# A bidirectional scan on one Trainium2 core: a state split between VectorE and GpSimd, decays in PSUM, text rows on another queue

## Chip, core, metric

One core of one Trainium2 (trn2) chip. The metric is the device time of one execution in microseconds (us), the median of three runs. All arithmetic of the stages discussed is fp32.

## What is computed

An image is cut into patches and embedded (64 tokens a picture), 77 text rows are appended, and the 16 x 141 tokens of width 192 go through a layer norm, a Mamba block in both directions, and a routed feed-forward of eight experts (top two). The Mamba block, per direction:

```python
xz = jnp.einsum('bld,ed->ble', x, in_w)
u, z = jnp.split(xz, 2, axis=-1)
...
dA = jnp.exp(jnp.einsum('bld,dn->bldn', delta, A))
dBu = jnp.einsum('bld,bln,bld->bldn', delta, Bm, u)
def step(h, inp):
    dA_t, dBu_t, C_t = inp
    h = dA_t * h + dBu_t
    y = jnp.einsum('bdn,bn->bd', h, C_t)
    return (h, y)
...
y = ys.transpose(1, 0, 2) + u * Dskip
y = y * jax.nn.silu(z)
return jnp.einsum('bld,od->blo', y, out_w)
```

There are 384 inner channels, 16 states n, and `A` is negative.

## The kernel before, in words

The program is written engine by engine (SP and the DMA queues, ACT = ScalarE, PE = TensorE, DVE = VectorE, POOL = GpSimd), with semaphores between them; each engine takes its instructions in the order of the code.

**Opening.** Eight tiles of patches are embedded on PE (L681), DVE takes their statistics (L1043, L1045), ACT the square root (`root`, L410), DVE normalises and the rows go by DMA into `h` (L296). ACT's queue first issues the identity and the three loads of text rows into `h` (L401 to L406); `root` stands behind them. The statistics of the first six tiles of `h` (L1063) wait for text rows and embedded rows; transposes, projections, convolution and softplus of the first pass follow, then the first scan. SP issues the weights of both directions ahead of the first store of embedded rows.

**Scan loop.** Eight passes `it` (four groups of four batches, two directions), of twelve steps `k` each (batch `b = k // 3`, channel block `m = k % 3`). The first two and the last two passes are written out, the four between run as two rounds of a loop. The row length is 16 states x 141 times = 2256. In a step:

- ACT: `decay` (L493) writes the 16 decays of 140 elements into `dA` (SBUF, two buffers), then some work for the next pass (copies out of PSUM, SiLU, softplus, taps of the convolution).
- DVE: `scan` (L1125) over 2256 elements into `X` (SBUF, three buffers), reading `dA` and the increments `inc` in PSUM; then small work, `mult_b` (L1114: increments of the next step, delta*u times the B rows in `bc`), and `mult_c` (L1137: states 14 and 15 of `X` times the C rows). In single steps also `conv` (k = 2, three instructions, L1103), `softplus_add` and `softplus_mult` (k = 9, L1147, L1153), `finish` (L1155: gate times the sum, after each batch) and `add_out` (L1163).
- POOL: `mult_c` (L1434) for states 0 to 13 of `X`, 1974 elements, once DVE's share is done.
- PE: `sum_states` (L766) of step k-2 adds 16 states with the identity as weights (first those of DVE, then those of POOL), plus the skip term; before and after it stand projections, convolution and output projection of the neighbouring passes.
- SP: `load_chunk` (L315) reloads B and C rows of a batch, two transfers of 1128 KB, into one of two halves of `bc`, once its last readers are through.

A scan may overwrite `X` only when PE has summed the step three back. `inc` takes five banks of PSUM (L190), the sum a sixth (`py`). At k = 1 PE makes the third projection of u for the next pass ahead of the sum. The first pass has an order of its own (`first_steps`, `first_inputs`). In the last pass statistics, normalisation and the router (L795, L810, L819) fill the place of the next pass's work, and at its last step DVE takes 10 of the 16 states of `mult_c`.

**Tail.** Routing tables, then 43 tiles of 128 rows through the experts, with gathers and scatters on POOL (L1413, L1425).

## Time and profile before

| what | us |
|---|---|
| runs of the kernel before | 1246.83, 1247.35, 1248.16 (median 1247.35) |
| the profiled execution, its own time | 1249.47 |
| its span, first to last instruction | 1247.7 |
| busy in the span: PE, DVE, ACT, POOL | 1036.7, 1022.0, 779.7, 560.8 |
| first scan starts; last scan starts | 92.87; 952.26 |
| from softplus_mult of the first pass to that of the seventh | 638.75 |

In rows a group reads: line, engine, operation, output <- inputs with shapes, count | busy us, mean ns of one | idle time of the engine before them and what ended it. A timeline row reads: start, length (us), engine, line, operation, [idle before <- what ended it]. A windows row reads: window, length, then busy us (x count) of PE, PEld (weight loads), DVE, ACT, POOL, the granted clock, the DMA share, GB/s. Neighbours on an engine overlap by up to 0.1 us.

### The profile page before, as it was taken

The numbers are of one execution on the slowest core, as the hardware profiler recorded it, in microseconds if no ns is written. First come the engines' busy times: TensorE is split into PE (matmuls) and PEld (weight loads), VectorE is DVE, ScalarE is ACT, GpSimd is POOL, SyncE is SP. The second block draws the span as 40 slices with busy tenths as digits, with TensorE's granted clock in tenths as the row PEclk, the third lists the DMA queues.
The fourth block names the chain that finished last, engine by engine and source line by source line (L and its number), as shares of the span: only waits on it lengthen the run. The fifth ranks groups of instructions, "written<-read, shape, count | busy, mean of one in ns | idle before, by whom it ended". The sixth has DMA issues, their size and how long they took to land. (4 is left out here: it accounts for less than half of the span.)

```text
span 1247.7 us, 18512 instructions
## 1 busy us (share of the span) xinstructions
PE 1036.7 (83%) x6422; PEld 936.0 (75%) x6422; DVE 1022.0 (82%) x1024; ACT 779.7 (62%) x2092; POOL 560.8 (45%) x189
## 2 busy tenths in 40 slices
PE   4769888887978988789898978966799529999996
PEld 4646677876967887687787878766688429999996
DVE  1678999989989999988999999899985675556553
ACT  0377997699769769767977985995463103333332
POOL 0003554544444554544545455453543045666664
PEclk8866988998988998898899889987789659999998
DMA  7140232222331223322222322222242832232232
GB/s 207 45 154 1 97 129 75 75 77 82 102 118 75 75 75 103 124 75 78 75 75 87 127 86 75 77 75 75 84 140 63 245 87 34 39 44 40 40 43 28
DMA packets 40450, 106.20 MB, mean 85 GB/s; under 512 B 9394, under 2 KB 27785, under 8 KB 32185
## 3 DMA queue, kind: packets, MB, share of 16 engines
q1 hardware_dynamic: 30718, 95.60, 23.4%
q0 software_dynamic: 8256, 8.64, 5.0%
q10 hardware_dynamic: 1403, 1.01, 0.3%
q8 instruction: 43, 0.70, 0.2%
q14 instruction: 30, 0.25, 0.1%
HBM read 96.01 MB, written 8.44 MB: 84 GB/s over the span
## 5 line engine op out<-in xcount | busy, mean ns | idle before, releaser
L1441 POOL TENSOR_TENSOR work<-work 128x1974 f32<-128x1974 f32 x96 | 417.9, 4353 | 542.5 <-DVE work L1142 542.5
L1135 DVE TENSOR_TENSOR_SCAN work<-work,px 128x2256 f32<-128x2256 f32 x96 | 465.4, 4848 | 26.1 <-ACT work L502 22.6
L502 ACT ACTIVATE work<-acts,negA 128x140 f32<-128x140 f32 x1536 | 474.0, 399 | 19.1 <-DVE work L1135 18.8
L780 PE MATMUL px<-work,ident 128*128 128x141 f32 x2672 | 369.7, 299 | 3.9 <-POOL work L1441 3.9
L780 PEld LDWEIGHTS px<-work,ident 128*128 128x128 f32 x2672 | 363.4, 206 | 4.9 <-POOL work L1441 4.3
L1122 DVE TENSOR_TENSOR px<-acts,work 128x2256 f32<-128x2256 f32 x96 | 241.2, 2512 | 3.0
L693 PE MATMUL pg<-xT,work 96*128 (+1 forms) x368 | 119.2, 476 | 41.3 <-ACT upad L422 16.9
L693 PEld LDWEIGHTS pg<-xT,work 96*128 96x128 f32 x368 | 77.3, 220 | 67.5 <-issue 48.9
L1425 POOL DMA_INDIRECT out<-acts,xp_w x43 | 88.6, 2060 | 75.1 <-DMA out<-acts,xp_w 56.4
L647 ACT ACTIVATE acts<-pg,acts 128x128 f32<-128x128 f32 x132 | 38.9, 365 | 102.5 <-PE pg L986 102.5
L977 PE MATMUL px<-acts 128*128 128x192 f32 x516 | 93.1, 330 | 0.0
L773 PEld LDWEIGHTS px<-acts,diagD 128*128 128x128 f32 x192 | 39.8, 228 | 59.8 <-DVE acts L1160 46.9
L977 PEld LDWEIGHTS px<-acts 128*128 128x128 f32 x516 | 81.6, 190 | 3.3 <-ACT acts L647 0.3
L773 PE MATMUL px<-acts,diagD 128*128 128x141 f32 x192 | 50.1, 349 | 40.7 <-DVE acts L1160 40.7
L761 PE MATMUL pg<-out_w,acts 128*94 128x192 f32 x276 | 59.6, 381 | 27.9 <-DVE h L1169 27.9
L777 PE MATMUL px<-work,ident 128*128 128x141 f32 x400 | 79.0, 331 | 0.0
L647 ACT ACTIVATE acts<-px,acts 128x128 f32<-128x128 f32 x126 | 37.2, 365 | 65.7 <-PE px L986 65.7
L761 PEld LDWEIGHTS pg<-out_w,acts 128*94 128x94 f32 x276 | 52.5, 194 | 32.1 <-DVE h L1169 29.4
L1351 DVE COPY acts<-work 96x1536 f32 x43 | 41.1, 956 | 39.8 <-DVE acts L1376 38.5
L777 PEld LDWEIGHTS px<-work,ident 128*128 128x128 f32 x400 | 69.3, 233 | 0.0
L986 PE MATMUL pg<-acts 96*128 96x128 f32 x528 | 64.6, 280 | 0.5 <-DVE acts L1367 0.5
L986 PEld LDWEIGHTS pg<-acts 96*128 96x128 f32 x528 | 63.8, 197 | 0.9 <-DVE acts L1367 0.9
(162 smaller groups left out, 1110.9 us busy)
## 6 DMA issues: line engine op xcount, KB each, us to landing
work<-bc_rows SPq DMA_DIRECT2D x64, 1128.0 KB, 8.4
work<-in_W2b SPq DMA_DIRECT2D x8, 579.0 KB, 10.5
work<-in_W1T SPq DMA_DIRECT2D x8, 576.0 KB, 9.9
work<-in_patches SPq DMA_DIRECT2D x1, 2304.0 KB, 17.3
out<-h SPq DMA_DIRECT2D x1, 1440.0 KB
normalised<-acts SPq DMA_DIRECT2D x2, 480.0 KB
work<-in_patches SPq DMA_DIRECT2D x1, 768.0 KB, 8.6
work<-in_b SPq DMA_DIRECT2D x8, 96.0 KB, 11.8
```

What stands on the lines that cost most here:

```text
L502: last = nc.scalar.activation(rows[:, n, t0:t1], delta[:, s, m, b * L + t0:b * L + t1], ACT.Exp, scale=negA[:, d, m, n:n + 1])
L693: last = nc.tensor.matmul(dst[:, half, 0:HG], in_w[0:KD, d, c, 128 * m:128 * (m + 1)], xT[0:KD, c, bass.ds(g * GT + half * HG, HG)], start ...
L761: last = nc.tensor.matmul(dst[0:TP, o // 2, D * (o % 2):D * (o % 2) + D], us[:, d, m, TP * j:TP * (j + 1)], out_w[:, d, m, :], start=(m == ...
L773: nc.tensor.matmul(dst, diagD[:, d, m, :], us[:, d, m, b * L:(b + 1) * L], start=(m == 0), stop=False, skip_group_check=True)
L777: nc.tensor.matmul(dst, ident[:, :], X[:, k % 3, n * L:(n + 1) * L], start=False, stop=False, skip_group_check=True)
L780: end = nc.tensor.matmul(dst, ident[:, :], X[:, k % 3, n * L:(n + 1) * L], start=False, stop=(n == cm - 1), skip_group_check=True)
L977: last = nc.tensor.matmul(px[:, 2 + s % 2, 0:D], mid[:, s % 2, f, :], w2[s % 2][:, D * f:D * (f + 1)], start=(f == 0), stop=(f == FM - 1))
L986: last = nc.tensor.matmul(pair[s % 2][:, 2 * f // FM, ST * (f % (FM // 2)):ST * (f % (FM // 2) + 1)], w1[s % 2][0:KD, c, 128 * f:128 * (f ...
L1122: nc.vector.tensor_tensor(by_state(inc), du[:, s, m, b * L:(b + 1) * L].unsqueeze(1).to_broadcast([128, NS, L]), by_state(bc[:, b % 2, 0, ...
L1135: nc.vector.tensor_tensor_scan(x, dec, add, 0.0, ALU.mult, ALU.add).then_inc(scan_d, 1)
L1425: pool.indirect_dma_start(out, bass.IndirectOffsetOnAxis(to_now[:, s:s + 1], 0), ye[:, s], None, compute_op=ALU.add).then_inc(ye_st[s], 16)
L1441: nc.gpsimd.tensor_tensor(x, x, bc[:, b % 2, 1, 0:o], ALU.mult).then_inc(hc_pool, 1)
```

## The change

States 0 to 6 (`NP` = 7, 987 elements) and 7 to 15 (1269 elements) are now treated apart.

- **DVE** has two scans a step: `scan_pool_states` (decays `dA_p` in PSUM, increments `inc_p` in SBUF) and `scan_own_states` (decays in SBUF, increments in PSUM). Between them it copies 141 elements of delta*u into PSUM (`copy_drive`), and `mult_b` reads that copy, so that one of its operands lies in PSUM; it covers 9 states. DVE's `mult_c` remains only at the very last step. `add_out` of part 0 moves from step 4 to step 3, behind `mult_b`.
- **POOL** multiplies by C for all 16 states, in two instructions, and by B for states 0 to 6 of the step two ahead (`mult_b`, into `inc_p`, two buffers). It is released by `scan_p` and `scan_d`.
- **ACT** writes nine decays, then, once the previous step's first scan is through, seven into `dA_p`, of which there is one buffer.
- **PE** waits for both parts of POOL within the sum. The third u projection stands behind the sum. The first pass uses the order of the others; its second and third z projections move ahead of the loop.
- **SP, queues**: the text rows are issued from POOL's queue, not ACT's; the backward weights are issued behind the first store of embedded rows; `load_chunk` waits for DVE's increments and POOL's products.

```diff
-        dA = dAf.rearrange("p (s n) -> p s n", s=2)
+        dA = dAf[:, 0:2 * DW].rearrange("p (s n) -> p s n", s=2)
+        inc_p = dAf[:, 2 * DW:].rearrange("p (s n) -> p s n", s=2)
...
-        inc = px[:, 0:5, :].rearrange("p a n -> p (a n)")[:, 0:CW]
+        inc = px[:, 0:3, :].rearrange("p a n -> p (a n)")[:, 0:DW]
+        drive = px[:, 2, DW - 2 * 512:DW - 2 * 512 + L]
+        dA_p = px[:, 3:5, :].rearrange("p a n -> p (a n)")[:, 0:PW]
...
+            load_weights(0, "f")
+            store_embedded(0, 0, 2)
+            load_weights(1, "b")
+            store_embedded(1, 2, ET)
...
+                for n in range(NP, NS):
+                    last = nc.scalar.activation(rows[:, n - NP, t0:t1], step, ACT.Exp, scale=negA[:, d, m, n:n + 1])
                 last.then_inc(dA_rdy, 1)
...
+                    act.wait_ge(scan_p, KI * it + k)
+                rows = by_state(dA_p)
+                for n in range(NP):
+                    last = nc.scalar.activation(rows[:, n, t0:t1], step, ACT.Exp, scale=negA[:, d, m, n:n + 1])
+                last.then_inc(dAp_rdy, 1)
...
-                if k == 1 and not late:
+                if k == 1 and late:
                     proj_u(*n, 2)
...
+                nc.vector.tensor_copy(drive, du[:, s, m, b * L:(b + 1) * L]).then_inc(drive_cp, 1)
...
+                nc.vector.tensor_tensor(by_state(inc), drive.unsqueeze(1).to_broadcast([128, NS - NP, L]),
+                                        by_state(bc[:, b % 2, 0, PW:]), ALU.mult).then_inc(dbu_d, 1)
...
+            def scan_pool_states(it, d, k):
+
+                need(dve, y_mm, KI * it + k - 2)
+                dve.wait_ge(bp_d, KI * it + k + 1)
+                dve.wait_ge(dAp_rdy, KI * it + k + 1)
+                scan_part(X[:, k % 3, 0:PW], dA_p, inc_p[:, k % 2, :], d).then_inc(scan_p, 1)
...
+            txt = a["txt"]
+            with nc.allow_non_contiguous_dma(reason="rows of 768 bytes"):
+                pool.dma_start(h[64:94, 0::3, :], txt[0::2, 0:30, :].rearrange("b t d -> t b d")).then_inc(ld_txt, 16)
...
+                need(pool, scan_p, KI * it + k - 1)
+                nc.gpsimd.tensor_tensor(by_state(inc_p[:, k % 2, :]), du[:, s, m, b * L:(b + 1) * L].unsqueeze(1).to_broadcast([128, NP, L]),
+                                        by_state(bc[:, b % 2, 0, 0:PW]), ALU.mult).then_inc(bp_d, 1)
...
+                        pool.wait_ge(scan_p, KI * it + k + 1)
+                        mult_c(k, slice(0, PW)).then_inc(hc_p, 1)
+                        if k + 2 < KI:
+                            mult_b(it, d, k + 2)
+                        elif more:
+                            mult_b(it + 1, 1 - d, k + 2 - KI)
+                        if not final(k, not more):
+                            pool.wait_ge(scan_d, KI * it + k + 1)
+                            mult_c(k, slice(PW, CW)).then_inc(hc_pool, 1)
```

On DVE, steps 9 and 10 of the first pass, before (L1135 the scan, L1147 and L1153 the softplus, L1122 `mult_b`, L1142 `mult_c`, L1160 `finish`):

```order
L1135 SCALAR_TENSOR_TENSOR work<-work,px 128x2256
L1147 SCALAR_TENSOR_TENSOR acts<-acts 128x1692
L1122 TENSOR_TENSOR px<-acts,work 128x2256
L1153 TENSOR_TENSOR acts<-acts 128x1692
L1142 TENSOR_TENSOR work<-work 128x282
L1135 SCALAR_TENSOR_TENSOR work<-work,px 128x2256
L1160 TENSOR_TENSOR acts<-px,acts 128x3x141
```

and now (L1117 both scans, L1101 `copy_drive`, L1143 and L1149 the softplus, L1110 `mult_b`, L1156 `finish`):

```order
L1117 SCALAR_TENSOR_TENSOR work<-px,work 128x987
L1101 COPY px<-acts 128x141
L1117 SCALAR_TENSOR_TENSOR work<-work,px 128x1269
L1143 SCALAR_TENSOR_TENSOR acts<-acts 128x1692
L1110 TENSOR_TENSOR px<-px,work 128x1269
L1149 TENSOR_TENSOR acts<-acts 128x1692
L1117 SCALAR_TENSOR_TENSOR work<-px,work 128x987
```

Each scan is now two, with the copy between them; the softplus instructions keep their places and both their operands in `acts` (SBUF).

On POOL the opening and the first steps of the loop are now (L1414 to L1416 the text rows, L1454 `mult_b`, L1460 `mult_c`):

```order
L1414 DMA h<-in_txt 30x8x192
L1415 DMA h<-in_txt 47x8x192
L1416 DMA h<-in_txt 77x8x192
L1454 TENSOR_TENSOR work<-acts,work 128x987 x2
L1460 TENSOR_TENSOR work<-work 128x987
L1454 TENSOR_TENSOR work<-acts,work 128x987
L1460 TENSOR_TENSOR work<-work 128x1269
```

The last three rows are one step and repeat; before, POOL's loop held one `L1441 TENSOR_TENSOR work<-work 128x1974` a step.

## Rows read from the trace of the kernel before

**Rows 1.** Windows: the first of six middle passes, and their sum and mean.
```profile
181.24:287.48 106.24, 91.22 (x550) 81.50 (x549) 100.68 (x51) 84.86 (x225) 52.60 (x12) 0.90 0.26 89
...
sum 638.75, PE 547.44 PEld 487.69 DVE 604.08 ACT 509.27 POOL 315.40; mean PE 91.24 PEld 81.28 DVE 100.68 ACT 84.88 POOL 52.57
```

**Rows 2.** Groups by form, DVE, 300 to 800 us: count, busy us, mean ns.
```profile
L1135 DVE TENSOR_TENSOR_SCAN work<-work,px 128x2256 f32<-128x2256 f32 x57 | 276.3, 4848 | 12.1 <-ACT work L502 12.1
...
L1122 DVE TENSOR_TENSOR px<-acts,work 128x2256 f32<-128x2256 f32 x56 | 140.7, 2512 | 1.7
...
L1142 DVE TENSOR_TENSOR work<-work 128x282 f32<-128x282 f32 x56 | 24.9, 446 | 0.0
...
L1103 DVE SCALAR_TENSOR_TENSOR acts<-upad,conv_w,acts 128x564 f32<-128x564 f32 x15 | 12.1, 804 | 0.4
...
L1153 DVE TENSOR_TENSOR acts<-acts 128x1692 f32<-128x1692 f32 x4 | 7.7, 1916 | 0.0
L1147 DVE SCALAR_TENSOR_TENSOR acts<-acts 128x1692 f32<-128x1692 f32 x4 | 7.6, 1898 | 0.0
```

**Rows 3.** Timeline of DVE: start us, us; two scans in neighbouring steps.
```profile
411.27 4.85 DVE L1135 TENSOR_TENSOR_SCAN work<-work,px 128x2256 f32<-128x2256 f32 x1
...
418.94 4.85 DVE L1135 TENSOR_TENSOR_SCAN work<-work,px 128x2256 f32<-128x2256 f32 x1
```

**Rows 4.** Groups by form, DVE, whole span: a copy of one element.
```profile
L1355 DVE COPY xp_w<-acts 128x1 f32 x43 | 6.2, 143 | 2.2 <-DMA acts<-normalised,xp_w 2.2
```

**Rows 5.** Groups by form, POOL, whole span: the same multiply, two sizes.
```profile
L1441 POOL TENSOR_TENSOR work<-work 128x1974 f32<-128x1974 f32 x95 | 415.9, 4378 | 540.4 <-DVE work L1142 540.4
...
L1441 POOL TENSOR_TENSOR work<-work 128x846 f32<-128x846 f32 x1 | 2.0, 1975 | 2.0 <-DVE work L1142 2.0
```

**Rows 6.** Timeline of DVE around 1003 us: multiplies with both operands in SBUF.
```profile
1002.60 0.69 DVE L1325 TENSOR_TENSOR acts<-acts,upad 94x516 bf16<-94x516 bf16 x1
1003.21 1.75 DVE L1323 TENSOR_TENSOR xT<-acts,upad 94x1536 bf16<-94x1536 bf16 x1
1004.87 2.40 DVE L1325 TENSOR_TENSOR acts<-acts,upad 94x516 bf16<-94x516 bf16 x1
```

**Rows 7.** Timeline of POOL, same stretch.
```profile
1003.36 3.35 POOL L247 TENSOR_TENSOR acts<-acts 94x1032 bf16<-94x1032 bf16 x1 [42.54 <-DVE acts L1325]
```

**Rows 8.** Timeline of ACT and its DMA queue, first 33 us.
```profile
2.20 29.39 ACTq L406 DMA_DIRECT2D h<-in_txt  x1
...
32.91 0.20 ACT L410 ACTIVATE rstd<-rstd 128x2 f32<-128x2 f32 x1
```

**Rows 9.** Timeline of DVE, first 41 us.
```profile
18.99 0.17 DVE L1032 TENSOR_SCALAR rstd<-lnt 128x2 f32<-128x2 f32 x1
33.15 0.17 DVE L1037 RECIPROCAL rstd<-rstd 128x2 f32<-128x2 f32 x1 [13.98 <-ACT rstd L410]
...
40.56 1.65 DVE L1063 BATCH_NORM_STATS2 stats<-h 94x6 f32<-94x192 f32 x6
```

**Rows 10.** Timeline of PE, first 30 us: embedding tiles 2 and 3.
```profile
21.25 4.21 PE L681 MATMUL pg<-work 128*128 128x192 f32 x12 [4.26 <-DMA work<-in_patches]
```

**Rows 11.** Groups by form, POOL: issue of a gather of 128 rows.
```profile
L1413 POOL DMA_INDIRECT acts<-normalised,xp_w x43 | 44.0, 1024 | 19.5 <-issue 12.5 <-DVE xp_w L1358 5.5 <-DVE xp_w L1363 1.5
```

**Rows 12.** Timeline of ACT, middle pass: sixteen decays of one step.
```profile
429.73 4.93 ACT L502 ACTIVATE work<-acts,negA 128x140 f32<-128x140 f32 x16
```

**Rows 13.** Timeline of PE, middle pass: start of one sum, of the matmuls behind.
```profile
428.90 0.40 PE L773 MATMUL px<-acts,diagD 128*128 128x141 f32 x2
...
433.00 3.97 PE L726 MATMUL pg<-upad,diag_conv 128*128 128x282 f32 x16
```

**Rows 14.** Line 318, loads of B and C rows: issue to landing.
```profile
DMA to landing us min/median/max: 6.2/8.4/14.2
```

**Rows 15.** Timeline of PE, last pass: the router in two neighbouring steps.
```profile
906.19 2.06 PE L810 MATMUL pg<-xT,acts 96*96 96x282 f32 x8
...
916.53 2.06 PE L810 MATMUL pg<-xT,acts 96*96 96x282 f32 x8
```

204 lines of the change are left out of this document (96 added, 108 removed).

## Prediction

> **What bounds the kernel now.** I read the windows over the six middle passes first, then the groups by form of the scan loop, then the timelines of each engine. The six middle passes take 638.75 us, 106.5 each, and DVE is busy 100.7 of them; PE 91.2, ACT 84.9, POOL 52.6 [rows 1]. DVE holds the loop and POOL is half idle. A bare step, from one scan to the next, is 7.67 us [rows 3]: a scan of 4.85, an increment product of 2.51 and a C product of 0.45 [rows 2], less 0.14 in overlaps. In the opening the reader is to see one gap: DVE has the first variances at 19.16 us and goes on at 33.15, since ACT's queue is held for 29.39 us by the third load of text rows and takes the root only at 32.91 [rows 8, 9].
>
> **DVE's step.** The C product goes (-0.45). The increment product falls from 2256 to 1269 elements: with a fixed part of about 0.14 [rows 4] it is 0.14 + 2.37 x 1269/2256 = 1.47 us. The two scans have the old elements and one fixed part more, 4.99. The copy of 141 elements is 0.14 + 141 x 1.05 ns = 0.29. Sum 6.75, less overlaps about 6.5: 1.17 saved a step, 14 a pass, and DVE's 100.7 become 86.6. Bounds: 0 to 0.3 us for the copy, whose like the trace does not show.
>
> **POOL's step.** Its multiply took 4.378 us for 1974 elements and 1.975 for 846 [rows 5]: 2.13 ns an element and 0.17 fixed. Now it has 987, 987 and 1269: 2.28 + 2.28 + 2.88 = 7.43 us, 89.2 a pass against 52.6. So POOL becomes the longest engine. The new increment product reads an operand that repeats. The nearest row with repeated operands is a bf16 multiply of 1032 elements in 3.35 us [rows 7], 3.25 ns an element, part of it waiting (below). So 987 elements cost between 2.28 and 3.2 us; I take 2.28, the rows of the same type and engine load, and keep the upper end for the range.
>
> **Two-operand work on both engines.** The row that decides: DVE's multiply of 516 elements takes 0.69 us while POOL is idle and 2.40 us when POOL is in its multiply; it ends at 1007.27, 0.56 after POOL's ends at 1006.71, as if it had only started then [rows 6, 7]. So a DVE instruction with both operands in SBUF does not run beside a POOL multiply. The scan, with one operand in PSUM, ran at 4.85 us beside POOL throughout [rows 2, 3]. The change keeps its scans, its `mult_b` and `finish` at one SBUF operand; what remains with two are the convolution (3 x 0.80) and the softplus (1.90 + 1.92), 6.2 us a pass [rows 2]. Before, POOL was always idle there; now it is nearly never. POOL loses these 6.2: 95.4 a pass. DVE loses the rest of a POOL instruction (half of about 2.5 on average) ahead of either softplus instruction and the first tap, and nearly a whole one ahead of the two other taps, which each follow a semaphore: 3 x 1.25 + 2 x 2.5 = 8.8, so DVE comes to 95.4 too. Were the exclusion absent, the pass would come to POOL's 89.2 and the stalls of the next paragraph: the first rival.
>
> **A pass, stepped.** With these durations, decays of 4.93 us in sixteen [rows 12] and sums of 4.10 us [rows 13], POOL starves once a pass. ACT's third copy of u now stands behind PE's last sum of the pass before, so ACT cannot run ahead; the decays of step 2 come about 11 us into the pass, DVE's convolution (with its waits) ends some 10 us after its second scan there, and scan 3 reaches POOL 3 to 4 us late. Afterwards DVE gains 0.9 a step on POOL, ACT's lumps (silu, softplus) are absorbed because `X` has three buffers, and the new single buffer of decays in PSUM costs nothing: seven decays, 2.2 us, fit into the 4.3 between two first scans. The B and C rows are reloaded once POOL has done a batch, and POOL needs them 9.7 us later (one step and one product); landing takes 8.4, at most 14.2 [rows 14]: 0.5 to 1 a pass. Sum: 95.4 + 3.6 = **99.0** a pass, six passes 594, so **-45** against 638.75.
>
> **Other terms.** Opening: with the text rows off ACT, the root comes at 19.4 and the first rows are normalised by 21.7. PE's embedding tiles 2 and 3 start at 21.25, when their patches land [rows 10], 4.21 and 2.5 us, tile 4 by 30.0; DVE takes 0.9 more, so the statistics that stood at 40.56 [rows 9] come at 31, -9.6. The text rows now compete with the patches; 1232 rows at 1.02 us for 128 [rows 11] are 9.9 us of issue on an idle POOL, early enough. I take **-8**, with -9.6 and +3 as ends. All behind it (weights, convolution, softplus) moves along; the backward weights are issued behind five stores but are wanted only after 45 us. "SBUF — State Buffer" of the Trainium skill, section "SBUF: two separate sides", speaks against this move: descriptors of a DMA issued from GpSimd are not written while VectorE is in a mode that takes both ports. DVE is idle most of these 20 us, so by that rule too I would leave the sum as it is; no row here shows such a load. First pass: nine steps at 1.17 give -10.5, the waits for POOL at the convolution and softplus give back 6 or more, **-3** (ends -10 and +4). Last pass: eight steps up to the router save 9; from there the router and the sums on PE set a pitch of 10.34 us [rows 15] which nothing here touches; **-8** (ends -12 and 0). The tail is unchanged; the experts' weights have time to land.
>
> Sum: -8 - 3 - 45 - 8 = -64. The profiled execution was 1249.47, 1.8 over its span and 2.1 over the median, so 1185.5 on its scale and **1183** on that of the runs.
>
> **Rivals.**
> (A) No mutual exclusion worth the name, or POOL instructions overlap their fixed parts: 92.5 a pass, six passes -84, opening -8, first -6, last -10: 1139. For it: the row that shows exclusion is bf16 work and one place, three times over. Against it: the end times fit to 0.6 us.
> (B) The engines are all near 95 and couple worse than my stepping says: PE was busy 91.2 at a granted clock of 0.90 [rows 1], and each idle stretch is followed by half-speed work; a pass of 103.5. Six passes -18, opening -8, last -4: 1217.
> (C) Slower: POOL's increment product costs the upper 3.2 us. A step is then 8.35, a pass 100.2 + 6.2 + 3.6 = 110, six passes +21; opening -8, first pass 0, last -4: 1256. It decides from 108.5 us a pass, or 3.1 us for that product. For it: it is the one POOL instruction that the trace lacks. The "GPSIMD Engine Reference" of the Trainium skill, section "Performance pitfalls for Q7 kernels", has a cost of its kind (about 102 cycles for each read command that does not pipeline); seven blocks of one operand would be an estimate of 0.6 us, 2.9 in all and 106 a pass. That alone would stay faster than before.
> (D) The change doesn't do what it says: the text rows arrive late from POOL's queue and the opening gains nothing or loses 3: 1191 to 1194, a variant of the forecast.
>
> **Chances.** Forecast with (D), 1165 to 1200: 0.48. (A) 0.20. (B) 0.26. (C) 0.06. The range leaves out the far half of (A), and (C) with the top of (B), from 104.5 us a pass on: 1140 to 1223. The measurement tells 0.2% from no change, 2.5 us. Faster by more than that 0.93, the same 0.01, slower 0.06.
>
> **What would show it.** Right: POOL over 90% busy in the middle passes with rows of 2.3, 2.3 and 2.9 us; DVE's convolution and softplus at 2 to 4 us an instruction instead of 0.8 and 1.9, its scans and `mult_b` unstretched; a window of 99 us for a middle pass; DVE's statistics of `h` at 31 to 33 us. Wrong: softplus at 1.9 us beside a busy POOL (A); a product with B of 3 us on POOL (C); POOL idle over 8 us a pass, waiting for scans that wait for PE or ACT (B); PE's clock below 0.88.

## The result and the profile after

The changed kernel takes **1229.28 us** (median of 4 runs, 1227.47 to 1234.96), the kernel before took 1247.24 beside it (1246.83 to 1248.16): a ratio of 0.9863, 95% interval 0.9828 to 0.9898. It is faster by 18 us, where 64 were forecast, and lies above the range. The profiled execution is one of 1227.47 us with a span of 1225.4.

Windows over the six middle passes, from the multiplication delta*u (L1149) of one pass to that of the next; columns as in [rows 1]: length, then busy us of PE, its weight load, DVE, ACT and POOL, granted clock, DMA share, GB/s. Two of the six, and the sum:

```profile
173.04:277.68 104.64, 90.32 (x563) 80.73 (x561) 92.79 (x64) 85.08 (x225) 87.77 (x37) 0.93 0.27 93
277.68:381.18 103.50, 88.05 (x537) 78.67 (x537) 92.81 (x64) 85.00 (x225) 87.77 (x37) 0.92 0.26 90
...
sum 624.61, PE 532.21 PEld 475.18 DVE 556.82 ACT 510.17 POOL 526.43; mean PE 88.70 PEld 79.20 DVE 92.80 ACT 85.03 POOL 87.74
```

The reader is to see that no engine is full any more: before, DVE was busy 100.7 of 106.5 us [rows 1]; now the longest is at 92.8 of 104.1, and POOL, which the forecast took for the bound, is idle for 16 us a pass. The six passes fell by 14.1 us. The same window took 625.0 us in two experiments below that leave this loop as it is (e4, e9), so its length repeats within 0.4 us.

Groups by form, DVE and then POOL, 173.04 to 797.65 us: count, busy us, mean ns, idle time ahead and what ended it.

```profile
L1117 DVE TENSOR_TENSOR_SCAN work<-work,px 128x1269 f32<-128x1269 f32 x72 | 200.2, 2781 | 0.0
L1117 DVE TENSOR_TENSOR_SCAN work<-px,work 128x987 f32<-128x987 f32 x72 | 158.8, 2205 | 44.5 <-ACT px L514 44.5
L1110 DVE TENSOR_TENSOR px<-px,work 128x1269 f32<-128x1269 f32 x73 | 108.1, 1481 | 3.4
L1082 DVE SCALAR_TENSOR_TENSOR acts<-upad,conv_w,acts 128x564 f32<-128x564 f32 x18 | 30.6, 1701 | 0.4
L1101 DVE COPY px<-acts 128x141 f32<-128x141 f32 x72 | 20.5, 284 | 0.0
L1143 DVE SCALAR_TENSOR_TENSOR acts<-acts 128x1692 f32<-128x1692 f32 x6 | 20.2, 3361 | 0.0
L1149 DVE TENSOR_TENSOR acts<-acts 128x1692 f32<-128x1692 f32 x6 | 19.3, 3215 | 0.0
L1156 DVE TENSOR_TENSOR acts<-px,acts 128x423 f32<-128x423 f32 x24 | 13.9, 577 | 19.5 <-PE px L775 19.5
```

```profile
L1460 POOL TENSOR_TENSOR work<-work 128x1269 f32<-128x1269 f32 x73 | 222.2, 3044 | 0.0
L1460 POOL TENSOR_TENSOR work<-work 128x987 f32<-128x987 f32 x72 | 164.2, 2281 | 95.0 <-DVE work L1117 94.8
L1454 POOL TENSOR_TENSOR work<-acts,work 128x987 f32<-128x987 f32 x72 | 151.9, 2109 | 3.2 <-DMA work<-bc_rows 3.1
```

DVE's pieces cost what they were put at: copy 0.28 us, product with B 1.48, scans 2.21 + 2.78. The operations with both operands in SBUF are stretched: convolution 0.80 to 1.70 us, softplus 1.90 to 3.36 and 1.92 to 3.22, against [rows 2]. That is (18 x 0.90 + 6 x 1.46 + 6 x 1.30)/6 = 5.5 us a pass; 92.8 - 5.5 = 87.3 is DVE's work without it.

The waits of the same stretch: us in total, times, longest.

```profile
POOL work L1460 <- DVE work L1117: 94.8, 46, 4.5
...
PE px L767 <- DVE acts L1156: 53.7, 12, 6.1
ACT px L514 <- DVE work L1117: 49.4, 18, 4.3
DVE work L1117 <- ACT px L514: 44.5, 30, 3.6
ACT acts L481 <- PE pg L745: 20.6, 11, 2.7
ACT upad L425 <- PE pg L688: 20.1, 7, 3.7
DVE acts L1156 <- PE px L775: 19.5, 6, 4.4
```

Before, DVE waited for the same two engines, over the window 181 to 820 us, the six passes of then:

```profile
DVE acts L1160 <- PE px L780: 17.6, 12, 4.6
DVE work L1135 <- ACT work L502: 14.6, 6, 2.5
```

These views tell most. DVE's busy time fell by 47.3 us over six passes, and its waits rose from 32.2 to 64.0. Every engine waits for the next one: POOL for DVE's scans, DVE for ACT's decays in PSUM (L514) and at `finish` (L1156) for PE's sums, ACT for DVE and PE, PE for `finish`. So the passes are no longer read from a busy time, but step by step. From the starts of the first scan of each step (as in [rows 3]) comes the mean pitch of the twelve steps of a middle pass, in us; a wait ahead of a scan counts in the step before. Step 2 holds the convolution, step 9 the softplus, steps 1, 4, 7 and 10 a `finish`; the first `add_out`, 0.94 us, has moved from step 4 to step 3:

```
step            10     11      0      1      2      3      4      5      6      7      8      9     sum
before        8.03   7.76   7.67  10.25  10.14   7.67   8.89  10.50   7.68   8.95   7.74  11.19  106.46
after         6.89   7.53   7.94  10.06  11.71   7.46   6.90   6.85   7.47  10.25   8.20  12.84  104.10
```

Step 10 shows what was promised for every step: 1.14 us less. Steps 3 and 4, taken together, and 5 get it too (5 also loses a wait for ACT, 2.45 us). Steps 2 and 9 have grown by 1.6 each, by exclusion. Steps 11, 0, 1, 6, 7 and 8 came to between -0.2 and +1.3 instead of -1.14: they hold waits.

Elsewhere: the first scan starts at 88.31 us (92.87 before), from there to the multiplication delta*u at 173.04 (181.24) it is 84.73 (88.37), and from the last one of the window above to the end it is 427.75 (427.7). So -4.6 - 3.6 - 14.1 + 0 = -22.3 between the two spans (1247.7 and 1225.4); between the medians it is 18, since the profiled execution of before was above its median and that of after was the shortest of its runs.

Opening: PE's third tile, ACT's root and DVE's statistics of `h` in the timelines of these engines, and the larger load of patches in the list of DMA issues (KB, us to landing; 17.3 before).

```profile
27.18 4.12 PE L676 MATMUL pg<-work 128*128 128x192 f32 x12 [11.59 <-DMA work<-in_patches]
```

```profile
17.80 0.20 ACT L413 ACTIVATE rstd<-rstd 128x2 f32<-128x2 f32 x1 [15.30 <-DVE rstd L1011]
```

```profile
36.37 1.65 DVE L1042 BATCH_NORM_STATS2 stats<-h 94x6 f32<-94x192 f32 x6 [0.37 <-DMA h<-work]
```

```profile
work<-in_patches SPq DMA_DIRECT2D x1, 2304.0 KB, 23.4
```

ACT's root comes 15 us earlier than in [rows 8], but the patches land 6 us later, and the tile that stood at 21.25 [rows 10] starts at 27.18. The statistics win 4.2 us [rows 9], not 9.6.

Last pass, timeline of DVE: the normalisation, eighteen instructions on 94 rows of `h` each, 5.30 us together before the change (L1174 there).

```profile
840.38 9.24 DVE L1170 TENSOR_SCALAR acts<-h,mean,rstd 94x192 f32<-94x192 f32 x18
```

### The profile page after: what moved, and what is told of

It reads as the page before. It is cut to its first block and busy times, and to the rows that moved or that the text cites. A ratio compares the mean times of both kernels' runs of the same rounds, so it can differ in the third digit from the quotient of the medians.

```text
span 1225.4 us, 18966 instructions
## 1 busy us (share of the span) xinstructions
PE 1010.3 (82%) x6422; PEld 914.7 (75%) x6422; DVE 957.8 (78%) x1129; ACT 780.7 (64%) x2092; POOL 843.4 (69%) x383
## 5 line engine op out<-in xcount | busy, mean ns | idle before, releaser
L1460 POOL TENSOR_TENSOR work<-work 128x987 f32<-128x987 f32 (+1 forms) x191 | 503.1, 2641 | 148.9 <-DVE work L1117 148.7
L775 PE MATMUL px<-work,ident 128*128 128x141 f32 x3072 | 429.2, 302 | 0.0
L506 ACT ACTIVATE work<-acts,negA 128x140 f32<-128x140 f32 x864 | 271.0, 399 | 5.9 <-DVE work L1117 5.6
L1117 DVE TENSOR_TENSOR_SCAN work<-work,px 128x1269 f32<-128x1269 f32 x96 | 267.0, 2781 | 0.0
L1117 DVE TENSOR_TENSOR_SCAN work<-px,work 128x987 f32<-128x987 f32 x96 | 211.7, 2205 | 68.2 <-ACT px L514 57.7
L1454 POOL TENSOR_TENSOR work<-acts,work 128x987 f32<-128x987 f32 x96 | 202.4, 2108 | 81.2 <-DVE acts L1149 78.0
L514 ACT ACTIVATE px<-acts,negA 128x140 f32<-128x140 f32 x672 | 209.3, 362 | 66.7 <-DVE work L1117 66.3
L1110 DVE TENSOR_TENSOR px<-px,work 128x1269 f32<-128x1269 f32 x96 | 142.2, 1481 | 4.8
L1437 POOL DMA_INDIRECT out<-acts,xp_w x43 | 87.3, 2029 | 76.1 <-DMA out<-acts,xp_w 49.5
L688 PE MATMUL pg<-xT,work 96*128 (+1 forms) x360 | 105.2, 439 | 27.7 <-ACT acts L462 16.7
L688 PEld LDWEIGHTS pg<-xT,work 96*128 96x128 f32 x360 | 70.3, 205 | 48.1 <-issue 32.2
L642 ACT ACTIVATE acts<-pg,acts 128x128 f32<-128x128 f32 x132 | 38.9, 366 | 102.4 <-PE pg L965 102.4
L721 PE MATMUL pg<-upad,diag_conv 128*128 128x282 f32 x240 | 62.5, 414 | 5.4 <-ACT upad L425 5.4
## 6 DMA issues: line engine op xcount, KB each, us to landing
work<-in_W2b SPq DMA_DIRECT2D x8, 579.0 KB, 10.6
work<-in_patches SPq DMA_DIRECT2D x1, 2304.0 KB, 23.4
```

The lines of the kernel that those rows point to most:

```text
L506: last = nc.scalar.activation(rows[:, n - NP, t0:t1], step, ACT.Exp, scale=negA[:, d, m, n:n + 1])
L514: last = nc.scalar.activation(rows[:, n, t0:t1], step, ACT.Exp, scale=negA[:, d, m, n:n + 1])
L688: last = nc.tensor.matmul(dst[:, half, 0:HG], in_w[0:KD, d, c, 128 * m:128 * (m + 1)], xT[0:KD, c, bass.ds(g * GT + half * HG, HG)], start ...
L775: end = nc.tensor.matmul(dst, ident[:, :], X[:, k % 3, n * L:(n + 1) * L], start=False, stop=(n == NS - 1), skip_group_check=True)
L1110: nc.vector.tensor_tensor(by_state(inc), drive.unsqueeze(1).to_broadcast([128, NS - NP, L]), by_state(bc[:, b % 2, 0, PW:]), ALU.mult).the ...
L1117: return nc.vector.tensor_tensor_scan(x, dec, add, 0.0, ALU.mult, ALU.add)
```

## The experiments

All start from the changed kernel; medians stand against its 1229.28 us, ratios against the kernel before, with their intervals. "Six passes" is the window of the six middle passes in the profiled execution, 624.6 us after the change. Line numbers in rows of an experiment are those of its own kernel.

### e1_u3: the third u projection ahead of the sum again

```diff
-                if k == 1 and late:
+                if k == 1 and not late:
                     proj_u(*n, 2)
```

> The third u projection of the next pass stands ahead of the sum again, as before the change. The changed kernel took 1229.3 us and its six middle passes 624.6. Theory A (DVE waits 7.4 us a pass for the seven decays in PSUM because ScalarE comes late out of its copies and SiLUs): the wait at step 2, 3.6 us, shrinks by 2 to 4 us, but the sum of the last step comes 2 us later and finish waits for it: passes of 102 to 104, 1217 to 1228 us. Theory B (TensorE is the engine that ties the pass): any order of the same matmuls gives the same pass within 0.5 us, 1227 to 1232.

Measured: 1239.89 us (1230.7 to 1249.1 in 10 runs), 0.994 [0.9907, 0.9974]; six passes 633.9. DVE's waits for decays fell from 44.5 to 29.5 us, its waits for the sum rose from 19.5 to 43.1. So the new place of the projection is worth 10.6 us beside the rest of the change. The cost isn't steady: the runs spread over 18 us, and of the six passes in the profile two show how it comes and goes (columns as above).

```profile
286.66:392.46 105.80, 90.68 (x550) 80.60 (x550) 92.94 (x64) 85.08 (x225) 87.72 (x37) 0.90 0.25 88
392.46:495.02 102.56, 87.39 (x550) 77.80 (x550) 92.90 (x64) 84.99 (x225) 87.78 (x37) 0.93 0.27 92
```

The pass of 102.56 us, at a granted clock of 0.93, is shorter than any of the changed kernel; the other five took 105.6 to 108.4. Whether the clock makes the waits or the waits the clock, these rows don't tell.

### e2_silu_late: SiLU of z in step 3 of its own pass

```diff
                     copy_z(it + 1, e, 2)
-                    silu_z(it + 1, e)
...
+                        if k == 3:
+                            silu_z(it, d)
```

> SiLU of z moves on ScalarE from step 11 of the pass before to step 3 of its own pass; nothing is added or removed. Theory A: steps 0 and 1 lose their waits for decays (0.8 and 2.4 us a pass), the one of step 2, which stands behind TensorE's third projection, stays: 2 to 3 us a pass, 624.6 to about 608, total 1212 to 1218. Theory B (TensorE, or the products on GpSimd, tie the pass): unchanged within 3 us of 1229.

Measured: 1228.69 us (4 runs), 0.9854 [0.9832, 0.9876]; six passes 624.5, waits for decays 46.0. Nothing moved: that lump of ACT's work is not what makes the decays late.

### e3_one_operand: no exclusion

```diff
-  nc.vector.scalar_tensor_tensor(dst, upad[:, m, :, o:o + L], conv_w[:, d, m, k:k + 1], dst, ALU.mult, ALU.add)
+  nc.vector.scalar_tensor_tensor(dst, upad[:, m, :, o:o + L], conv_w[:, d, m, k:k + 1],
+                                 drive.unsqueeze(1).to_broadcast([128, GB, L]), ALU.mult, ALU.max)
-  nc.vector.scalar_tensor_tensor(delta[:, s], du[:, s], 0.0, delta[:, s], ALU.max, ALU.add)
+  nc.vector.scalar_tensor_tensor(by_level(delta[:, s]), by_level(du[:, s]), 0.0, flat_level, ALU.max, ALU.add)
-  nc.vector.tensor_tensor(du[:, s], delta[:, s], us[:, s], ALU.mult)
+  nc.vector.tensor_tensor(by_level(du[:, s]), by_level(us[:, s]), flat_level, ALU.mult)
```

`flat_level` is 47 elements of a constant in PSUM, repeated 36 times. In step 4 DVE also waits for its own convolution before it overwrites `drive`.

> From the second pass on the convolution's third block and both softplus instructions of VectorE take one operand from PSUM instead of SBUF (other numbers, so the outputs of these steps are not the reference's; counts and sizes are kept). Theory C (mutual exclusion of two-operand work in SBUF): their times go back from 1.70 to 0.8 us (convolution) and from 3.36 and 3.21 to 1.9, 5.5 us a pass on VectorE; if VectorE's order of work ties the pass, 4 to 6 us a pass, 1195 to 1205 in all. Theory A: the waits for decays take up most of it, 0 to 2 us a pass, 1217 to 1229. If there is no exclusion, the instructions stay at 1.7 and 3.3 us.

Measured: 1184.23 us (1179.4 to 1188.3), 0.9512 [0.9486, 0.9539]; six passes 580.12, 96.7 each: four of 95.6 to 95.7 us at a granted clock of 0.98, one of 98.4 at 0.97 and one of 99.1 at 0.91. Two of its groups by form over those passes:

```profile
L1086 DVE SCALAR_TENSOR_TENSOR acts<-upad,conv_w,px 128x564 f32<-128x564 f32 x18 | 14.4, 799 | 0.4
...
L1167 DVE TENSOR_TENSOR acts<-acts,px 128x1692 f32<-128x1692 f32 x6 | 11.4, 1908 | 0.0
```

Same sizes, a POOL as busy (86.1 a pass; in the changed kernel 87.7, so its own share of the exclusion is 1.6), one operand moved to PSUM: 0.80 and 1.91 us, as before the change. The exclusion costs 44.5 us of six passes, 7.4 a pass, and some 45 of the whole. The stretched instructions are 5.5 of the 7.4; the rest is what waits behind them (ACT's waits for DVE fell from 49.4 to 19.7 us, DVE's at `finish` from 19.5 to 8.0, five of the six now 1.0 to 1.1). The waits for decays stayed at 44.4, and 96.7 is not the 92.5 that the first rival gave a pass without exclusion. Two causes, then, and this is one.

### e4_text_behind: the text rows wait for the patches

```diff
+            pool.wait_ge(ld_patch[1], 16)
             with nc.allow_non_contiguous_dma(reason="rows of 768 bytes"):
                 pool.dma_start(h[64:94, 0::3, :], ...
```

> GpSimd's queue issues the text rows only when the second lot of patches has landed. In the changed kernel that lot took 23.4 us to land instead of 17.3, and the six first tiles of h had their statistics at 36.4 us. If the text rows took the patches' share of the DMA engines, the patches land at 21 us as before the change, the statistics start at 30 to 32, and all behind them comes 4 to 6 us earlier: 1223 to 1226. If they land late for another reason, or the text rows then come too late (issue 4.7 us, landing under 10), no gain or a loss: 1229 to 1234.

Measured: 1236.24 us, 0.992 [0.9892, 0.9948]; six passes 624.98. The patches landed 13.0 us after issue instead of 23.4, but the text rows then came last:

```profile
41.43 1.65 DVE L1042 BATCH_NORM_STATS2 stats<-h 94x6 f32<-94x192 f32 x6 [17.70 <-DMA h<-in_txt]
```

The first scan was at 96.7 us. What the one transfer gains the other loses.

### e5_own_three_less and e6_psum_three_less: ACT lighter, in two ways

```diff
-                for n in range(NP, NS):
+                for n in range(NP, NS - 3):
```

and, in the other kernel,

```diff
-                for n in range(NP):
+                for n in range(NP - 3):
```

with the three rows set once to 0.5.

> Of the nine decays of VectorE's own states in SBUF, ScalarE computes six; the other three are a constant 0.5 (so this part of the computation is left out). ScalarE has 0.93 us a step less to do (3 x 0.31), 11.2 a pass; the decays in PSUM start that much earlier but still take seven exponentials from the release of their single buffer. Theory 'ScalarE's whole load' (it is late because its 85 us a pass come in lumps): the 44 us of VectorE's waits for decays in PSUM mostly go, six middle passes 624.6 -> about 590, and the same as in the run with three less in PSUM. Theory 'the single buffer' (seven exponentials behind the scan that frees it): the six passes fall by less than 10 us here. Theory 'neither' (GpSimd and exclusion set it): 620 to 625 here and in the next.

> Of the seven decays in PSUM ScalarE computes four; the other three are a constant 0.5 (this part of the computation is left out). Same 0.93 us a step less on ScalarE as in the run before, but here the chain from the release of the single buffer to the next scan is shorter too. Theory 'ScalarE's whole load': the same time as the run before, within 0.3%. Theory 'the single buffer': at least 10 us less than the run before, six middle passes about 590. Theory 'neither': 620 to 625.

Measured: 1213.31 us, 0.9744 [0.9724, 0.9764], six passes 607.4; and 1207.44, 0.9691 [0.966, 0.9722], six passes 613.2. The waits of DVE in the first of them, 172.23 to 779.66 us:

```profile
DVE work L1122 <- ACT px L515: 32.6, 22, 3.6
DVE acts L1161 <- PE px L776: 16.5, 6, 3.6
```

Neither theory holds as it was put. With 11 us a pass less on ACT a pass lost 2.9 and 1.9 us. In the profiled executions the kernel with the shorter chain behind the single buffer has the longer loop; by the medians it is 5.9 us the faster, where its theory asked for 10 or more (the profiled execution of the other, 1209.27 us, was its fastest by 4). That speaks against the latency of that buffer; e17 below tests it from another side. But part of ACT's work is on the path: steps 0, 6 and 8 fell by 0.7, 0.8 and 0.9 us (table below), just the 0.93 that was taken off, and steps 1 and 2 did not.

### e7_no_psum_copy: the product with B reads delta*u from SBUF

```diff
-  tensor_tensor(by_state(inc), drive.unsqueeze(1).to_broadcast([128, NS - NP, L]),
+  tensor_tensor(by_state(inc), du[:, s, m, b * L:(b + 1) * L].unsqueeze(1).to_broadcast([128, NS - NP, L]),
```

> VectorE's product with B takes delta*u from SBUF instead of from the copy in PSUM (the copy is still made), so it has two operands in SBUF like the row L1143. If exclusion is a matter of two SBUF operands, the product (1.48 us a step now) is lengthened by as much of GpSimd's running instruction as it meets: 2.5 to 3.2 us a step, VectorE +15 to +20 us a pass, time 1229 -> 1310 to 1340. If the exclusion went by the engine being busy at all (whatever the operand), nothing changes: 1229 within 3.

Measured: 1286.89 us (1286.4 to 1289.6), 1.033 [1.0312, 1.0349]; slower than the kernel before. Groups by form over its six middle passes, 668.05 us:

```profile
L1110 DVE TENSOR_TENSOR px<-acts,work 128x1269 f32<-128x1269 f32 x73 | 218.5, 2993 | 3.4
...
L1149 DVE TENSOR_TENSOR acts<-acts 128x1692 f32<-128x1692 f32 x7 | 32.1, 4579 | 0.0
```

The same product takes 2.99 us instead of 1.48. DVE and POOL come to 110.3 and 102.4 us a pass. The loss, 7.2 a pass, is less than the 15 to 20 expected, since of DVE's 17.5 us more over half went into its old idle time: its waits for decays fell from 44.5 to 1.4 us. Having that operand in PSUM, for a copy of 0.28 us (which this kernel still makes), is what makes the split of the states worth having: without it the change is a loss of 40 us, with it a gain of 18.

The Trainium skill, page "SBUF — State Buffer", section "Who interferes with whom", says that a VectorE instruction with two SBUF inputs contends with a GpSimd instruction that reads SBUF, and that one with at most one, outside the modes that take both ports, does not. By that rule the product would be held up here and not in the changed kernel; the trace agrees, 2.99 against 1.48 us.

### e8_du_on_gpsimd: delta*u made by POOL

```diff
-                        if more and k == 9:
-                            softplus_mult(it + 1, e)
...
                             mult_c(k, slice(PW, CW)).then_inc(hc_pool, 1)
+                        if more and k == 9:
+                            nc.gpsimd.tensor_tensor(du[:, s], delta[:, s], us[:, s], ALU.mult).then_inc(du_d, 1)
```

> The product delta*u of the next pass (1692 elements, 1.9 us alone on VectorE, 3.2 beside GpSimd) is made by GpSimd in step 9, behind its last product with C, instead of by VectorE. GpSimd: +3.8 us a pass (87.7 -> 91.5, 0.17 + 1692 x 2.13 ns, as its 1269 elements take 2.88), VectorE: -3.2 (92.8 -> 89.6). Theory 'coupling' (no engine is full, each step ends with whoever is late): between -1 and -2.5 us a pass, 1229 -> 1215 to 1223. Theory 'GpSimd sets the pitch' : +1 to +3.8 us a pass, 1229 -> 1236 to 1252, since its idle time (16 us a pass) is waits that cannot be filled.

Measured: **1206.88 us** (1201.25 to 1208.17), 0.9667 [0.9638, 0.9697], with e11 below the fastest of the kernels that leave nothing out. Its six middle passes:

```profile
sum 601.60, PE 531.29 PEld 474.23 DVE 538.15 ACT 508.77 POOL 548.49; mean PE 88.55 PEld 79.04 DVE 89.69 ACT 84.79 POOL 91.42
```

A pass lost 3.8 us, more than either theory gave: 3.1 in step 9, the whole of the stretched instruction, 0.6 and 0.8 in steps 1 and 7, less what step 11 gave back. POOL took its 3.7 us more out of idle time, and its waits for DVE went from 94.8 to 50.7 us. It is one more sign that POOL does not set the pace.

### e9_text_on_act and e11_du_gps_text_act: the text rows' queue

```diff
-                pool.dma_start(h[64:94, 0::3, :], ...).then_inc(ld_txt, 16)
+                act.dma_start(h[64:94, 0::3, :], ...).then_inc(ld_txt, 16)
```

and so for the two other loads; in e11 delta*u is on POOL too.

> The three loads of text rows go back to ScalarE's queue, behind the identity matrix, and all else stays as changed. Theory 'the text rows' loads take the patches' turn' (patches landed 23.4 us after issue with them on GpSimd's queue, 17.3 with them on ScalarE's): patches near 17, PE's third embedding tile at 21, the root behind the first rows near 32 and the statistics of h near 38 to 40: the first scan 2 to 4 us later than 88.3, time 1229 -> 1231 to 1233. Rival 'the patches' late landing has cost all that the early root gave': the first scan within 1 us of 88 to 92 (its spread in the runs so far), no difference in time.

> delta*u on GpSimd in step 9 and the text rows on ScalarE's queue again, nothing left out. It is what the run with delta*u on GpSimd gave (1206.9) plus what the text rows' queue is worth: 1209 to 1211 by the first theory of the text rows, 1204 to 1208 by its rival.

Measured: 1229.12 us, 0.9857 [0.9814, 0.9899], and 1207.07, 0.9681 [0.9654, 0.9708]: no difference to their partners at 1229.28 and 1206.88. In e9 the patches are back at

```profile
work<-in_patches SPq DMA_DIRECT2D x1, 2304.0 KB, 16.4
```

and the first normalisation at 29.82 us is late again; the two cancel. First scans in the profiled executions: 88.7 and 92.5 us with the text rows on ACT; with them on POOL ahead of the patches, from 86.8 to 92.9 over sixteen kernels. So the 4.6 us between the two openings above is no more than they vary, and the move of the text rows is worth nothing that these runs can tell.

### e10_both_lighter: no exclusion and ACT lighter

The edits of e3 and e5 together.

> Both edits at once: VectorE's convolution and softplus operations take one of their two inputs from PSUM (the convolution adds nothing up and the softplus and delta*u use a constant level in place of their second factor), and three of the nine decays in SBUF are a constant 0.5, so those parts of the computation are left out. Theory 'the losses add up' (exclusion 44.5 us, ScalarE's load 17 us of six middle passes): 624.6 - 44.5 - 17 = 563, 93.9 a pass, near the 92.5 that a pass without exclusion was put at by hand. Rival 'they hide one another' (with the lumps shorter, ScalarE's work has less cover on VectorE, so its lightening is worth more): below 555. Rival 'something third is under both': 575 to 580.

Measured: 1175.9 us, 0.9429 [0.9408, 0.945]; six passes 578.1. In the six passes ACT's relief, worth 17 us beside the exclusion, is worth 2 without it; by the medians it is 16 and 8. The third outcome held for the six passes: something lies under both.

### e12_du_gps_u_ahead: delta*u on POOL, u projection ahead

The edits of e8 and e1 together.

> delta*u on GpSimd in step 9 and the third projection of u ahead of the sum again, nothing left out. With delta*u on VectorE this order cost 10.6 us (1239.9 against 1229.3): the waits for decays in PSUM fell from 44.5 to 29.5 us but those of the finish for PE rose from 19.5 to 43.1. Theory 'PE's sums are late because GpSimd's product with C is' : GpSimd is no less loaded here, so the order costs about as much again: 1214 to 1219. Rival 'the order was dear only beside the step of softplus': 1203 to 1208.

Measured: 1224.62 us (median of five runs, 1219.68 to 1233.02; a sixth took 1239.07), 0.9795 [0.9767, 0.9822]. The order costs 18 us here, against 10.6 with delta*u on DVE. The rival fell. That it costs more here is not shown: the intervals of the four kernels leave room for equal costs.

### e13_dt_behind and e14_du_gps_dt: another projection behind the sum

In step 7 PE makes a delta projection ahead of the sum that `finish` awaits, and it waits for ACT's copy of the one before. Timeline of PE in the changed kernel: the projection at 457.20 held up by ACT, then the sum (6.50 us for what took 4.03 at 451.21); and DVE's `finish`, which waits 4.31 us.

```profile
451.21 4.03 PE L775 MATMUL px<-work,ident 128*128 128x141 f32 x32
455.17 1.21 PE L745 MATMUL pg<-dbl,dt_w 12*128 12x282 f32 x4
457.20 1.74 PE L745 MATMUL pg<-dbl,dt_w 12*128 12x282 f32 x4 [0.82 <-ACT acts L481]
458.87 0.84 PE L767 MATMUL px<-acts,diagD 128*128 128x141 f32 x2
459.50 6.50 PE L775 MATMUL px<-work,ident 128*128 128x141 f32 x32
```

```profile
466.04 0.60 DVE L1156 TENSOR_TENSOR acts<-px,acts 128x423 f32<-128x423 f32 x1 [4.31 <-PE px L775]
```

The hold of 0.82 us is not by itself what makes that sum long. The same step in two later passes, the windows of its sum (PE, its weight load, DVE, ACT, POOL, granted clock) and the `finish` behind it:

```profile
565.57:569.60 4.03, 4.03 (x35) 3.89 (x33) 3.03 (x3) 4.03 (x14) 2.73 (x2) 1.00 0.55 221
667.81:674.27 6.46, 6.46 (x34) 6.32 (x33) 2.18 (x1) 5.01 (x17) 6.45 (x3) 0.61 0.19 75
```

```profile
569.63 0.60 DVE L1156 TENSOR_TENSOR acts<-px,acts 128x423 f32<-128x423 f32 x1 [1.03 <-PE px L775]
674.30 0.60 DVE L1156 TENSOR_TENSOR acts<-px,acts 128x423 f32<-128x423 f32 x1 [4.31 <-PE px L775]
```

In both passes PE had waited 0.82 us for ACT ahead of its projection. At a granted clock of 1.00 (2.4 GHz) the sum takes 4.03 us and `finish` waits 1.03; at 0.61, most of it at 1.2 GHz, it takes 6.46 and `finish` waits 4.31. So the wait in step 7 goes with PE's clock; over the six passes it is 4.4, 2.7, 4.3, 1.0, 4.3 and 2.7 us.

```diff
-                if k == 7 and not late:
-                    dt_proj(*n, 1)
                 if k == 7 and late:
+                    dt_proj(*n, 1)
                     dt_proj(*n, 2)
```

> One move on TensorE from the changed kernel: in step 7 the second delta projection stands behind the sum of step 5 instead of ahead of it (ahead, it waits for ScalarE's copy of the first projection, which now stands behind ScalarE's decays in PSUM, and the sum that VectorE's finish awaits is queued behind it). Theory 'TensorE's sum waits out a round trip to ScalarE': VectorE's waits for the finish fall from 19.5 us to under 8 over six passes; six middle passes 624.6 -> 608 to 616, time about 1215 to 1221. Rival 'ScalarE is then late instead' (its copy of the second projection comes behind the sum, 4 us later, and the decays of step 8 and the softplus behind it): waits for decays grow by as much, 1226 to 1240.

> delta*u on GpSimd in step 9 and the second delta projection behind the sum. If both gains add up: 1206.9 less what the run before gives (by the theory 8 to 14 us): 1193 to 1199. If they take the same idle time (the finish's waits are 14.5 us there already): 1202 to 1206. By the rival: 1207 to 1218.

Measured: 1243.12 us (1241.9 to 1243.6), 0.9967 [0.9954, 0.9979], six passes 635.6; with delta*u on POOL 1219.37, 0.9782 [0.9766, 0.9798], 613.9. The first theory fell, the rival held: `finish` waits for PE no more, but DVE's waits for decays rose from 44.5 to 75.1 us, 3.9 of it in each step 8, and steps 7 and 8 grew by 0.7 and 0.5 us. ACT was needed sooner than the sum.

### e15_sum_of_twelve: PE lighter

```diff
                 for n in range(NS):
+                    if 8 <= n < 12 and not last:
+                        continue
```

> TensorE's sum leaves out four of sixteen states (states 8 to 11), in all passes but the last: about 1.0 us a step less at full clock, 12 a pass, and the sum's end comes as much earlier. Theory 'TensorE's lateness is the third cause': waits for the finish (19.5 us) fall under 6, ScalarE's for the u projections (20 us) too, six middle passes 624.6 -> about 600 to 610. Rival 'ScalarE and VectorE alone set it': waits of VectorE for decays unchanged at 44, six middle passes 618 to 624. With less to do TensorE may be granted a lower clock: then between.

The edit goes further than that text says: `last` is true in the very last step alone, so the sums of the last pass are lighter too, all but one.

Measured: 1213.84 us (1211.3 to 1215.3), 0.9725 [0.9709, 0.9741]. Its six middle passes, and then DVE's groups by form in the last pass, of the changed kernel (797 to 950 us) and of this one (801 to 950):

```profile
sum 621.13, PE 494.13 PEld 427.25 DVE 556.82 ACT 509.62 POOL 526.15; mean PE 82.36 PEld 71.21 DVE 92.80 ACT 84.94 POOL 87.69
```

```profile
L1117 DVE TENSOR_TENSOR_SCAN work<-px,work 128x987 f32<-128x987 f32 x14 | 30.9, 2204 | 11.8 <-PE px L775 10.4 <-ACT px L514 1.4
...
L1156 DVE TENSOR_TENSOR acts<-px,acts 128x423 f32<-128x423 f32 x6 | 3.5, 587 | 11.8 <-PE px L775 11.8
```

```profile
L1119 DVE TENSOR_TENSOR_SCAN work<-px,work 128x987 f32<-128x987 f32 x14 | 30.9, 2204 | 6.7 <-ACT px L514 5.5 <-PE px L777 1.2
...
L1158 DVE TENSOR_TENSOR acts<-px,acts 128x423 f32<-128x423 f32 x6 | 3.5, 588 | 5.2 <-PE px L777 5.2
```

Two answers. In a middle pass a quarter of the sum is worth 0.6 us, so the load of these sums is not the third cause, though its granted clock also fell, from 0.93 to 0.87, and took part of the gain back. In the last pass it is the path: DVE's waits for PE fall from 22.2 to 6.4 us, and from the seventh delta*u to the end it is 412.4 us instead of 427.7.

### e16_du_gps_finish_later: `finish` behind the product with B

```diff
-                        if k in (4, 7, 10):
-                            finish(it, d, (k - 4) // MD)
...
                             mult_b(it, d, k + 1)
+                        if k in (4, 7, 10):
+                            finish(it, d, (k - 4) // MD)
```

and so for the `finish` in step 1; delta*u is on POOL.

> delta*u on GpSimd in step 9, and VectorE's finish stands behind its product with B of the same step instead of ahead of it, so 1.48 us of the wait for TensorE is filled (nothing left out). Theory 'the wait is on the path': up to 1.5 us a pass less in step 7 and some in step 1, 1206.9 -> 1198 to 1203. Rival 'TensorE's next sum waits for the finish' (PE waits 32.6 us for it over six passes): the later finish delays that sum by 1.5 us and the time rises to 1208 to 1216.

Measured: 1219.85 us, 0.9783 [0.9766, 0.9799]; six passes 618.1 against 601.6. The rival held: PE's next sum begins at `finish`, PE's waits for it rose from 32.6 to 52.6 us over the six passes, and coming 1.5 us later there costs 2.7 us a pass.

### e17_ahead and e18_ahead_one_operand: ACT's lead given back

```diff
-                if k == 0:
-                    act.wait_ge(zero_col, 2 * it + 1)
-                else:
-                    act.wait_ge(scan_p, KI * it + k)
+                need(act, dAp_rdy, KI * it + k)
...
-                scan_part(X[:, k % 3, 0:PW], dA_p, inc_p[:, k % 2, :], d)
+                scan_part(X[:, k % 3, 0:PW], inc[:, 0:PW], inc_p[:, k % 2, :], d, ALU.min)
```

> ScalarE writes its seven exponentials to the same place in PSUM without waiting for the scan that reads it; VectorE's scan of GpSimd's states takes the increments of its own states (in PSUM too, same size) in place of those decays, with minimum instead of product (so the decays of seven states are computed and not used). Same work on every engine, but ScalarE may run as far ahead as its two buffers for the other nine states let it, as in the kernel before. Theory 'the lookahead that the single buffer took away' : VectorE's waits for decays fall from 44 us to under 20 over six middle passes, those passes from 624.6 to 598 to 606 (the 4 us a pass that are not explained). Rival 'ScalarE is late whatever the buffer' (it waits for TensorE's projections): 618 to 625.

> The same, and VectorE's convolution and softplus operations take one of their two inputs from PSUM (those parts of the computation are left out, as in the run with that edit alone, 580.1 for six middle passes). Theory 'lookahead': 553 to 562, the 92.5 a pass that was worked out without exclusion; time about 1158 to 1165. Rival: 574 to 580, time about 1180 to 1184.

Measured: 1236.53 us, 0.9911 [0.9889, 0.9933], six passes 630.8; and, with e3's edit besides, 1187.71, 0.9534 [0.9517, 0.9551], 580.7. The waits of the first, 176 to 800 us:

```profile
DVE work L1113 <- ACT px L511: 43.1, 24, 3.7
DVE acts L1153 <- PE px L772: 20.7, 6, 4.3
...
ACT upad L425 <- PE pg L685: 37.7, 12, 4.4
ACT work L506 <- DVE work L1113: 30.9, 6, 5.2
```

The lookahead is not it either. ACT, let free of the scan, waits for PE's projections instead (`upad`: 20.1 to 37.7 us), and DVE waits for its decays as before. So no run here shows a cost of the single buffer in PSUM, as the forecast had it.

The steps of these kernels, in the manner of the table above:

```
step            10     11      0      1      2      3      4      5      6      7      8      9     sum
after         6.89   7.53   7.94  10.06  11.71   7.46   6.90   6.85   7.47  10.25   8.20  12.84  104.10
e3            6.90   7.80   7.77   9.67   9.01   7.46   6.89   6.85   7.75   8.34   8.20  10.05   96.69
e5            6.89   7.53   7.23  10.52  11.71   7.46   6.89   6.85   6.63   9.76   7.29  12.47  101.23
e10           6.89   7.54   6.95  10.13   9.01   7.47   6.89   6.85   7.96   9.24   7.37  10.05   96.35
e8            6.90   8.09   7.89   9.51  11.72   7.47   6.89   6.85   7.57   9.43   8.20   9.75  100.27
e13           6.89   7.53   8.20  10.37  11.72   7.46   6.89   6.85   7.52  10.93   8.74  12.82  105.93
e15           6.89   7.53   7.70   9.25  11.71   7.46   6.89   6.85   8.01  10.19   8.20  12.84  103.52
```

Between e3 and e10, ACT's relief takes 0.8 from each of steps 0 and 8 and gives 0.5 and 0.9 back in steps 1 and 7, where PE's sums and projections are late: the wait only changes its owner.

## Why the prediction was wrong, by its own steps

**DVE's step** was right: 0.28, 1.48 and 4.99 us against 0.29, 1.47 and 4.99; 87.3 us a pass without the exclusion (e3) against 86.6.

**POOL's step** was right for the two products with C (2.28 us, and 2.88 where nothing holds the larger one up, as at 301.80 us; its mean of 3.04 holds the exclusion) and high for that with B: an operand that repeats costs 2.11 us, less than the 2.28 of the plain one. 86.1 us a pass without the exclusion (e3), against 89.2. Rival (C) falls with it.

**Two-operand work on both engines** was right as a mechanism, and its parts were put too high. DVE was to lose 8.8 us a pass and lost 5.5; POOL was to lose 6.2 and lost 1.6 (87.7 against 86.1 in e3). So DVE and POOL, both put at 95.4, are at 92.8 and 87.7. That its worth in the pass, the difference between the forecast's 99.0 and the 92.5 of rival (A), was 6.5 where e3 measures 7.4, is in part luck: the forecast had it in POOL's busy time, and the runs have 2 of the 7.4 us in waits of DVE, ACT and PE.

**A pass, stepped** is the step that failed: 104.1 us instead of 99.0, and without the exclusion 96.7 instead of 92.5. 5.1 x 6 = 31 of the 46 us between forecast and result are here. It took the pass to be POOL's busy time plus one stall, 95.4 + 3.6; POOL is busy 87.7 and waits 15.8 for DVE's scans. Three of its sentences did not hold. "ACT's lumps are absorbed": they are not, 2.9 us a pass hang on ACT's load while the exclusion is there (e5), in the steps 0, 6 and 8. "DVE gains 0.9 a step on POOL": so it does in steps 3, 4, 5 and 10, but six of the other eight wait for decays or a sum. "POOL starves once a pass": it waits 46 times in six passes, 15.8 us in each. That the third copy of u stands behind PE's last sum and makes step 2 late was right (a wait of up to 3.6 us at that scan), yet e1 shows that the other order costs more. That the single buffer costs nothing was right, as far as e17 shows. Behind these lies what the stepping left out: a ring in which `finish` on DVE frees PE's sum, the sum stands ahead of a projection, ACT's copy of that and the decays behind it hold the next scan, and that scan and the product on POOL hold the next sum. Three changes of order (e1, e13, e16) moved its waits from one engine to another and made it longer; a fourth (e2) changed nothing. It also left out PE's clock, on which the wait at `finish` in step 7 hangs (1.0 us at a granted clock of 1.00, 4.3 at 0.61).

**Opening**, -8: missed in size. The root came as said (17.8 us), the statistics of `h` at 36.4 instead of 31, since the text rows took the patches' turn: the sentence that they "compete" was there, and no more than 1.6 us (the -9.6 taken as -8) was set against it. e9 and e11 put the move at 0, e4 puts the other way out at +7. Of the Trainium skill's rule in "SBUF — State Buffer", section "SBUF: two separate sides" (descriptors of a DMA issued from GpSimd are not written while VectorE is in a mode that takes both ports), no run here shows an effect: with the text rows on either queue the time is the same.

**First pass**, -3: -3.6. The forecast got there as -10.5 and +6 or more, and no run takes the two apart.

**Last pass**, -8: 0. The saving of eight steps was counted to the router, but PE sets the pace from step 6 on (e15: 15 us of that stretch hang on its sums) and was late already: before the change DVE waited 14.7 us for them in the last pass; and the normalisation takes 3.9 us more beside POOL. This step too had a cause wrong, not only a size.

**Rivals.** (B), worse coupling, is what happened: its pass of 103.5 us was 0.6 short, its sign of POOL idle over 8 us for scans is there with 15.8. Its reason, half-speed work behind each idle stretch of PE, holds in part. On the mean the clock did not fall: 0.89 to 0.92 in the six passes before, 0.92 to 0.95 now. But half-speed work is on the path, in the sum that `finish` awaits in step 7, in some passes and not in others behind the same 0.82 us of waiting (565.57 and 667.81 us, above). It had -8 and -4 for the ends; with 0 for both it would have given 1229, a fit of the number only. (D) was true in its first half: the opening gains nothing that can be told.

**What stays open**: the 4 us a pass between e3's 96.7 (e10's 96.4) and the 92.5 that stepping gave without exclusion; DVE's own work there is 87.3 and POOL's 86.1, so some 9 us are waits. About 1 us of the 4 is the two passes of e3 that took 98.4 and 99.1 us, at granted clocks of 0.97 and 0.91, where the other four took 95.6 to 95.7 at 0.98. The load of ACT and its lead were reduced or given back with the exclusion gone, the chain behind the PSUM buffer and the load of PE's sums with it in place, and none carried the 4 us alone. No run holds PE's clock fixed, so its whole share is not known either. That the rest is the latency of the ring above is argued from where the waits stand (steps 1, 7 and 8), not shown; a second accumulator for the sums would test it, and the PSUM of this kernel has no room left for one.
